# Low-rank weights in plain transfers, a third S2 slot, weight sums a unit earlier, products of I at the start, last quarter summed in SBUF

**Profile.** How to read it: one execution, slowest core, us unless ns; L and a number is a source line. 1 busy time by engine, 2 the same in 40 slices (tenths; PEclk the granted TensorE clock), 3 DMA queues, 4 the chain that set the end, 5 groups by cost and what they waited for, 6 DMA issues and landing times.

```text
span 1343.9 us, 15397 instructions
## 1 busy us (share of the span) xinstructions
PE 1296.3 (96%) x5684; PEld 1066.5 (79%) x5684; DVE 955.5 (71%) x1028; ACT 460.1 (34%) x543; POOL 155.2 (12%) x258
## 2 busy tenths in 40 slices
PE   7999999996999999989999999999999999999996
PEld 5888778885788888867888888888888888888785
DVE  5437676553676677766876966868898897778996
ACT  3332132221324432222232344333433345444451
POOL 3001200110013300001101100101100110100022
PEclk9999999997999999989999999999999999999999
DMA  9764986667999956848878664574875887867477
GB/s 350 284 195 159 308 267 224 224 216 195 300 353 301 276 210 221 183 173 304 305 271 290 247 222 154 156 244 142 227 250 188 336 267 218 228 172 243 103 207 169
DMA packets 90621, 315.28 MB, mean 235 GB/s; under 512 B 18980, under 2 KB 18980, under 8 KB 84148
## 3 DMA queue, kind: packets, MB, share of 16 engines
q1 hardware_dynamic: 59908, 243.30, 53.1%
q0 software_dynamic: 30640, 71.01, 19.9%
HBM read 212.44 MB, written 102.83 MB: 235 GB/s over the span
## 4 chain that ended last, share of the span: by engine, by line
PE 65%; DMA 13%; DVE 10%; issue 7%; ACT 2%; POOL 1%; POOLq 0%; SPq 0%; DVEq 0%; ACTq 0%
PE ps L2497 31%; PE ps L1337 26%; DMA stage_all<-lrw 4%; PE ps L1295 3%; DMA x_raw<-in_W 2%; PE ps L2453 2%; DMA w_raw<-w_sum 2%; PE ps L1253 1%; DVE xq L2233 1%; DMA lr_raw<-lrw 1%; DVE w_lo L973 1%; ACT w_hi L802 1%; DVE b_lo L2252 1%; DMA out_y<-stage_all 1%; DMA x_raw<-w_sum 1%
## 5 line engine op out<-in xcount | busy, mean ns | idle before, releaser
L1337 PE MATMUL ps<-b_hi,w_hi 128*128 128x512 f32 x888 | 348.4, 392 | 11.9 <-DVE w_lo L973 11.9
L1337 PE MATMUL ps<-b_lo,w_hi 128*128 128x512 f32 x888 | 347.3, 391 | 0.0
L1337 PE MATMUL ps<-b_hi,w_lo 128*128 128x512 f32 x888 | 346.9, 391 | 0.0
L2497 PE MATMUL ps<-b_hi,w_hi 128*128 128x512 f32 x784 | 305.7, 390 | 2.9 <-DVE w_lo L2246 1.4
L2497 PE MATMUL ps<-b_lo,w_hi 128*128 128x512 f32 x784 | 305.1, 389 | 0.0
L2497 PE MATMUL ps<-b_hi,w_lo 128*128 128x512 f32 x784 | 305.0, 389 | 0.0
L1337 PEld LDWEIGHTS ps<-b_hi,w_hi 128*128 128x128 f32 x888 | 167.7, 189 | 50.4 <-DVE w_lo L973 15.5
L1337 PEld LDWEIGHTS ps<-b_hi,w_lo 128*128 128x128 f32 x888 | 167.7, 189 | 35.3
L1337 PEld LDWEIGHTS ps<-b_lo,w_hi 128*128 128x128 f32 x888 | 167.7, 189 | 34.8
L2497 PEld LDWEIGHTS ps<-b_hi,w_hi 128*128 128x128 f32 x784 | 147.2, 188 | 35.5 <-DVE w_lo L2246 2.3
L2079 ACT CAST w_hi<-wq 128x1024 fp32r<-128x1024 f32 x98 | 103.3, 1054 | 209.4 <-PE ps L2497 196.5
(11 more groups left out here) (182 smaller groups left out, 1268.4 us busy)
## 6 DMA issues: line engine op xcount, KB each, us to landing
x_raw<-in_xT SPq DMA_DIRECT2D x56, 512.0 KB, 6.5
wq<-w_ops SPq DMA_DIRECT2D x28, 1024.0 KB, 5.0
w_raw<-in_W SPq DMA_DIRECT2D x55, 512.0 KB, 7.6
xq<-in_xT SPq DMA_DIRECT2D x44, 512.0 KB, 6.2
out_y<-stage POOLq DMA_DIRECT2D x39, 512.0 KB, 5.7
w_raw<-w_sum SPq DMA_DIRECT2D x25, 512.0 KB, 6.3
w_sum<-x_raw SPq DMA_DIRECT2D x24, 512.0 KB, 7.6
out_y<-stage_all POOLq DMA_DIRECT2D x48, 256.0 KB, 5.8
```

Of the source, the lines that this page charges most:

```text
L1337: last = pe.matmul(bank[:, :], w[n % 2][:, c, t * P:(t + 1) * P], x[:, 2 * j + c, :], start=(j == 0 and c == 0 and w is w_hi and x is b_hi ...
L2497: last = pe.matmul(out, w[:, h, c, col:col + P], b[x], start=(po in (Q1, Q2, Q5, Q3) and c == 0 and i == 0), stop=(c == 3 and i == 2), ski ...
```

**Old kernel.**

- time, median of 3 runs: 1344.02 us (1343.38 to 1344.32)
- time of the profiled execution: 1345.95 us
- its span: 1343.9 us
- TensorE busy: 1296.3 us (96%)
- VectorE, ScalarE, GpSimd busy: 955.5, 460.1, 155.2 us
- DMA: 315.28 MB, mean 235 GB/s
- first matmul starts at: 8.84 us
- matmuls in a full window of 32 us at granted clock 1.00: 143
- DMA share in the four windows of 32 us from 352 to 480 us: 0.94, 0.96, 1.01, 0.96

**Reference program.**

```python
def layer0(x, A, B, ids):                       # rank 16, 8 adapters
    Bx = einsum('bni,bri->bnr', x, B[ids])
    return einsum('bnr,bor->bno', Bx, A[ids])

def layer1(x, ids, W, lora_A, lora_B):          # rank 16, 16 adapters
    xr = einsum('bsi,bir->bsr', x, lora_A[ids])
    return einsum('bsi,io->bso', x, W) + einsum('bsr,bro->bso', xr, lora_B[ids])

x = x + layer0(x, L0_A, L0_B, ids0)
x = x + layer1(x, ids1, W, L1_A, L1_B)
```

**Modification.**

- `lr_raw` and `lr_more` are each loaded by four transfers of 32 rows, in place of one whose source is broadcast four times. Those of `lr_more` are issued by SyncE and no longer by GpSimd.
- S2 sums have three places in SBUF and not two (the third is `lr_raw`); the second tile of an S2 sum goes straight to the place of the sum, so the four `w_raw` tiles carry the first tiles only. `a0_late`, which shares the third place, waits for it.
- `w_add` runs two units ahead of use at the end of VectorE's work on a unit, where it ran one unit ahead at its beginning. The second tiles of F3 and F5 are asked for a unit earlier.
- TensorE begins with 16 products of the identity with itself, whose result is not used.
- The adapter ids are loaded from ScalarE's queue.
- The last quarter C21 of the last product: the `out_y` tiles that it is added to are loaded into SBUF some 10 units before the end, VectorE adds the PSUM bank to both targets, and SyncE stores both plainly. ScalarE's copies and GpSimd's accumulating stores for it are gone.

```diff
...
@@ -139,16 +139,7 @@
-    raw_of, raw_plan = {}, []
-    for n in range(PRODUCTS * UNITS):
-        p, o, u = at(n)
-        raw_of[n] = len(raw_plan)
-        raw_plan.append(n)
-        if o == P6:
-            raw_plan.append(n)
-    def main_raw(n):
-        return raw_of[n] % RAWS
+    FIRST = PRODUCTS * UNITS
@@ -299,7 +290,7 @@
-    s2 = [u3[:, 4 + 2 * i:6 + 2 * i, :] for i in range(2)]
+    s2 = [u3[:, 4 + 2 * i:6 + 2 * i, :] for i in range(2)] + [lr_raw[:, :].rearrange("p (c n) -> p c n", c=2)]
...
@@ -409,7 +401,7 @@
         if n // UNITS == P6:
-            return s2[n % 2]
+            return s2[n % UNITS % 3]
         if keep_use(n) is not None:
...
@@ -491,15 +483,9 @@
                     pool.wait_ge(*stage_free(stage_at["pst", h, g]))
-            pool.dma_start(lr_raw[:, :], lrw[2 * p + b, :, half * HD:(half + 1) * HD].unsqueeze(0)
-                           .broadcast_to([4, 2 * R, HD])).then_inc(lr_loaded, 16)
-            if (b, half) == (1, 0):
-                for s in range(2):
-                    last = max(k for k, (kind, q, _) in enumerate(stage_plan) if k % STAGES == s
-                               and (kind == "pst" or q < p or q == p and not (p and kind == "c21")))
-                    pool.wait_ge(*stage_free(last))
-                pool.dma_start(lr_more, lrw[2 * p + b, :, HD:D].unsqueeze(0).broadcast_to([4, 2 * R, HD])
-                               ).then_inc(lr_more_loaded, 16)
+            for c in range(4):
+                pool.dma_start(lr_raw[2 * R * c:2 * R * (c + 1), :], lrw[2 * p + b, :, half * HD:(half + 1) * HD]
+                               ).then_inc(lr_loaded, 16)
...
@@ -612,39 +600,30 @@
             sp.dma_start(x_raw[i][:, 2 * j:2 * j + 2, :], xT[2 * p + b, 2 * half + j // 2, :, j % 2, :, :]
                          ).then_inc(x_loaded[i][j], 16)
-        def raw_free(r):
-            n = raw_plan[r]
+        def raw_free(n):
             p, o, u = at(n)
-            if raw_of[n] == r:
-                if o == P1:
-                    sp.wait_ge(postsum_done, u + 1)
-                elif two_blocks(p, o):
-                    sp.wait_ge(presum_done, presums.index(n) + 1)
-                else:
-                    sp.wait_ge(w_ready, n + 1)
-            else:
+            if o == P1:
+                sp.wait_ge(postsum_done, u + 1)
+            elif two_blocks(p, o):
                 sp.wait_ge(presum_done, presums.index(n) + 1)
-        def load_raw(r):
-            n = raw_plan[r]
-            p, o, u = at(n)
-            if r >= RAWS:
-                raw_free(r - RAWS)
-            block = {P1: A11, P2: A12, P6: A22, P4: A22, P3: A12, P5: A21}.get(o)
-            kind = {P7: S3}.get(o)
-            if raw_of[n] != r:
-                block, kind = None, S3
-            if kind is None:
-                src = unit_of(W[block], u)
-            else:
-                sp.wait_ge(*sum_kept(kind, u))
-                src = unit_of(w_sum[kind], u)
-            sp.dma_start(w_raw[r % RAWS][:, :, :], src).then_inc(w_loaded[r % RAWS], 16)
+            else:
+                sp.wait_ge(w_ready, n + 1)
+        def load_raw(n):
+            _, o, u = at(n)
+            if n >= RAWS:
+                raw_free(n - RAWS)
+            if o == P7:
+                sp.wait_ge(*sum_kept(S3, u))
+                src = unit_of(w_sum[S3], u)
+            else:
+                src = unit_of(W[{P1: A11, P2: A12, P6: A22, P4: A22, P3: A12, P5: A21}[o]], u)
+            sp.dma_start(w_raw[n % RAWS][:, :, :], src).then_inc(w_loaded[n % RAWS], 16)
         def store_sum(kind, u):
             if kind == S2:
-                sp.dma_start(unit_of(w_sum[S2], u), s2[u % 2]).then_inc(s2_stored[u % 2], 16)
+                sp.dma_start(unit_of(w_sum[S2], u), s2[u % 3]).then_inc(s2_stored[u % 3], 16)
                 return
             sp.dma_start(unit_of(w_sum[S3], u), s3_tile(u)).then_inc(s3_stored[u % 4], 16)
@@ -662,6 +641,15 @@
         def load_second(n):
             _, o, u = at(n)
+            if o == P6:
+                if u < 2:
+                    sp.wait_ge(a1_ready, 2)
+                elif u > 2:
+                    sp.wait_ge(w_ready, n - 3 + 1)
+                    sp.wait_ge(s2_stored[u % 3], 16 * (u // 3))
+                sp.wait_ge(*sum_kept(S3, u))
+                sp.dma_start(w_tile(n)[:, :, :], unit_of(w_sum[S3], u)).then_inc(s2_loaded[u % 3], 16)
+                return
             use = keep_use(n)
             if use < 4:
                 sp.wait_ge(x_ready, 4 * P4 + use + 1)
@@ -691,6 +679,18 @@
+        def load_lr_more(i):
+            p, b, _, _ = lr_plan[i]
+            for g in range(2):
+                sp.wait_ge(*stage_free(stage_at["pst", 1, g]))
+            for s in range(2):
+                sp.wait_ge(*stage_free(max(k for k, (kind, q, _) in enumerate(stage_plan) if k % STAGES == s
+                                           and (kind == "pst" or q < p or q == p and not (p and kind == "c21")))))
+            for c in range(4):
+                sp.dma_start(lr_more[2 * R * c:2 * R * (c + 1), :], lrw[2 * p + b, :, HD:D]
+                             ).then_inc(lr_more_loaded, 16)
...
@@ -723,8 +723,6 @@
-        sp.dma_start(ids[:, 0, :], shared.ids0).then_inc(ids_loaded, 16)
-        sp.dma_start(ids[:, 1, :], shared.ids1).then_inc(ids_loaded, 16)
         load_x(0, X11, 0)
...
@@ -768,8 +764,11 @@
                 store_kept(n + 1)
+            for m in range(unit(0, P6, 0), unit(0, P7, 0)):
+                if n == (unit(0, P2, 3 + at(m)[2]) if at(m)[2] < 3 else m - 2):
+                    load_second(m)
             for m in range(unit(0, P3, 0), unit(1, P1, 0)):
-                if n == (unit(0, P4, 2) + keep_use(m) if keep_use(m) < 4 else m - 3):
+                if n == (unit(0, P4, 2) + keep_use(m) if keep_use(m) < 4 else m - 4):
                     load_second(m)
@@ -777,6 +776,8 @@
                 load_weights(n + 3)
+            if n in lr_load_at and lr_plan[lr_load_at[n]][1:3] == (1, 0):
+                load_lr_more(lr_load_at[n])
             for use in job_sums.get(n - 1, []):
...
@@ -894,8 +895,9 @@
-        w_split_first = -1
-        for n in range(w_split_first, LAST + 1):
+        act.dma_start(ids[:, 0, :], shared.ids0).then_inc(ids_loaded, 16)
+        act.dma_start(ids[:, 1, :], shared.ids1).then_inc(ids_loaded, 16)
+        for n in range(-1, LAST + 1):
             p, o, u = at(n)
@@ -948,15 +950,11 @@
             dve.wait_ge(*w_came(n))
             use = keep_use(n)
             if two_blocks(p, o):
-                r = raw_of[n] + 1
-                second = w_raw[r % RAWS] if use is None else raw
                 if use is None:
-                    dve.wait_ge(w_loaded[r % RAWS], 16 * (r // RAWS + 1))
+                    dve.wait_ge(s2_loaded[u % 3], 16 * (u // 3 + 1))
                 else:
                     dve.wait_ge(x_loaded[X21][use % 4], 16 * (use // 4 + 2))
-                if (p, o) == (0, P6) and u > 1:
-                    dve.wait_ge(s2_stored[u % 2], 16 * (u // 2))
-                last = dve.tensor_tensor(raw[:, :, :], w_raw[main_raw(n)][:, :, :], second[:, :, :],
+                last = dve.tensor_tensor(raw[:, :, :], w_raw[n % RAWS][:, :, :], raw[:, :, :],
                                          ALU.subtract if o == P3 else ALU.add)
                 if n not in begun:
                     last.then_inc(presum_done, 1)
...
@@ -1162,8 +1160,8 @@
             if n < LAST:
-                if n + 1 in presums:
-                    w_add(n + 1)
+                if n < 0:
+                    w_add(0)
                 if ends_p5:
@@ -1225,9 +1223,9 @@
                 add_last(at(n - 1)[0], at(n - 1)[2])
-            if n < 0 or n == LAST:
+            if n == LAST:
                 continue
-            if u in (3, 7):
+            if n >= 0 and u in (3, 7):
                 if P1 < o < P5:
@@ -1238,6 +1236,8 @@
                 late_t2(late_t2_at[n])
+            if n + 2 in presums:
+                w_add(n + 2)
@@ -1316,6 +1316,13 @@
+        def wake():
+            pe.wait_ge(eye_done, 2)
+            for _ in range(16):
+                pe.matmul(j_ps[:, 0:P], eye[:, :], eye[:, :], start=True, stop=True)
+        wake()
         for n in range(LAST):
...
@@ -1899,14 +1913,6 @@
-        def store_last(t):
-            g, m = GROUP[M5][C21], 4 * (C21 // 2) + 8
-            pool.wait_ge(*quarter_done(M5, C21, t))
-            pool.wait_ge(stage_stored[GROUP[M7][C21]][1], 16 * stage_stores(M7, C21, 1))
-            pool.dma_start(y_at(batch(1, C21 % 2), m + t)[:, t % 2, :], stage[:, g, t, :], accum_op=ALU.add
-                           ).then_inc(stage_stored[g][1], 16)
...
@@ -2019,6 +2021,13 @@
                 src = t2_kept[c, :, j, :, :]
             sp.dma_start(tmp[e % TMPS][:, :, :], src).then_inc(tmp_loaded[e % TMPS], 16)
+        def load_u3(h):
+            i = U3_TMPS[h]
+            sp.wait_ge(*tmp_free(max(range(i, len(tmp_plan), TMPS))))
```

(127 more changed lines are left out.)

**Estimate beforehand.** TensorE, busy 96% of the span, was taken to bound the kernel. Gains of 16 + 4 + 3 + 3 = 26 us, with 4 given back, led to a forecast of 1322 us, range 1312 to 1333.

**After the run.** The kernel now needs 1.5% less time.

| | before | after |
|---|---|---|
| time, median | 1343.7 us (1340.41 to 1344.32) | 1323.34 us (1319.42 to 1323.78) |
| ratio, with its 95% interval | | 0.9847 [0.9822, 0.9872] |
| span of the profiled execution | 1343.9 us | 1321.4 us |
| TensorE busy | 1296.3 us (96%) | 1299.6 us (98%) |

The time fell by 20.4 us, and the span of the profiled execution by 22.5. To see where, the span is cut at five landmarks of TensorE that both kernels have: the last `p_mm` of P2, the first `p_mm` of P7, the last `p_mm` of P4, the first matmul of the second part (batches 4 to 7), and the last matmul. Each is the start of a matmul in the trace. The four kernels of the experiments stand in the same table; all columns but the first are lengths, in us. The column of P6 holds its eight units and the first of P7, nine times 24 matmuls, which take 49.0 us without a wait.

The account below looks back on a forecast made before the run.

Parts of the forecast that it names:

- The broadcast transfers: Low-rank weight loads: four plain transfers take 10 to 14 us each instead of 22.35 and 25.27, winning 16 us of waits.
- The second wait: TensorE's 6.4 us wait for `w_lo`, from the second broadcast use holding VectorE 25.27 us; claimed to go with plain transfers.
- The clock: Matmuls in the two stretches with the long waits ran at a lower granted clock, costing 4.9 us; 4 counted as won.
- Sums a unit ahead should return 3: Seven other `w_lo` waits, 5.5 us, mostly S2 and F3 sums: a third slot and earlier sums return 3 us.
- way to a slower kernel: SyncE's in-order queue stops for stored sums, tiles come late, P3 and P5 waits exceed the gain: near 1350 us; slower 0.04.
- The start gives 0: Start: products of I save at most about 2 us, but a transfer they do not hasten ends the `in_stk` wait: 0.
- The end: Last window, 11.2 us without matmuls: plain stores from SBUF instead of an accumulating one return 3 us.
- The 4 us given back for colliding loads: From 352 to 480 us the DMA share stays above 0.9, so moved-up loads collide there, costing 4 us.

**Why the prediction was right, and which terms were not.**

The forecast was 1322 us, and 1323.34 was measured. The main cause was named rightly: each of the late low-rank weights was read by one transfer with a broadcast source, and plain transfers alone, put into the kernel before, made the stretch behind them 20.0 us shorter, of 26.4 with the whole change. That the sum agreed so closely is luck. The prediction counted 26 us won and gave 4 back. In the traces the parts that won gave 32.0 us, 10 more than that net 22, and two losses that it did not have, 5.1 us in the product P6 and 4.2 at the start, took 9.3 back.

**The broadcast transfers were the main cause.** The prediction said that the weights `lr_raw` and `lr_more` came late because each was read by one transfer with a broadcast source, and that four plain transfers would win 16 us of waits and 4 us of clock. The stretch from the product P3 to the first matmul of the second part (batches 4 to 7) became 26.4 us shorter, and TensorE's wait for `lr_w` fell from 11.7 to 0.4 us. Two runs show that the form did it: with plain transfers alone, on the same queue, the kernel before fell to 0.9897 of its time [0.9862, 0.9931], and its stretch by 20.0 us; with the broadcast put back into the changed kernel, on the new queues, the 11.9 us wait returned and the time was 0.9979 [0.9958, 1.0]. In the first four batches the broadcasts of 512 KB landed 11.4 to 25.3 us after their issue in the two kernels with them; a set of four plain transfers was complete 4.4 to 12.6 us after its first issue in the others. With the broadcast put back, the DMA share fell to 0.26 from 330 to 334 us, about 4 of 16 engines, while one of these transfers, with its 4 copies, was under way and TensorE waited for it. The Trainium skill, "DMA: Bandwidth & Descriptors", section "Rules for kernel authors", says that a leading broadcast of c copies confines a transfer to at most c DMA engines, and to put a dimension that is a multiple of 16 outermost. The trace agrees as far as that share of 0.26 goes, but no run here shows the engines of one transfer apart, nor the split into four without the change of layout.

**The second wait has two remedies.** The prediction put the 6.4 us wait for `w_lo` at 583 us down to the same broadcast, in its second use of 25.27 us. It goes with plain transfers alone, but it also stays away with the broadcast put back in the changed kernel, where SyncE issues `lr_more`: there VectorE waited 4.0 us for the weights and not 11.6, with the same work in the same order around it. That share of the gain belongs to either; no run changed the queue alone.

**The clock was sized too carefully.** The prediction counted 4 of 4.9 us of slower matmuls behind the two waits. Both windows run at clock 1.00 after the change, so nothing of the 4.9 is left. The prediction also expected 10 to 14 us for each set of four transfers and so kept 2 us of the first wait; the two sets behind that wait took 6.1 and 8.0 us, and 0.4 us of it stayed.

**"Sums a unit ahead should return 3" held in half and failed in P6.** The prediction counted 3 of 5.5 us of smaller waits for `w_lo`. Those behind P3, 3.0 us besides the wait of 6.4, fell to 0.4, and did so with the broadcast put back too; with plain transfers alone 3.1 us of waits for `w_lo` stayed there. In P6, the other half, the change lost 5.1 us (from the end of P2 to the end of the first unit of P7 it took 57.9 us and not 52.8). A third place and an earlier sum do not help as long as SyncE, in its order, asks for the second tile of a sum only after the sum before it is made and its store issued: load, sum and store issue follow one another, 6 to 8 us a round against 5.44 us of matmuls. Before the change the second tiles were asked for ahead of that wait, through the four `w_raw` places. With the load moved ahead of the wait in SyncE's stream, the stretch took 49.2 us, 8.7 less, and the kernel 0.9814 of the time of before [0.9785, 0.9843]. The prediction read the third slot as the limit. It did name, as its way to a slower kernel, that SyncE's queue stops at a wait and later tiles come late, but looked for it in P3 and P5; it came in P6.

**"The start gives 0" failed.** P2 ended 4.2 us later. The prediction said that the wait for `in_stk` ends by a transfer that the products of I do not hasten, and counted nothing; it overlooked that the ids, which GpSimd's gathers wait for, went to another queue. Issued by ScalarE beside the first large loads of SyncE they landed at 4.73 us and not at 2.49, GpSimd's gathers moved by 2.2 us, and TensorE waited 3.9 us for `a_lo`. With the ids put back ahead of the large loads, P2 ended 2.3 to 3.5 us earlier than in the kernels with them on ScalarE's queue, but still 1.9 us later than before the change; what holds the rest is open. The products of I did what the prediction allowed them, at most 2 us: the first 24 matmuls took 5.7 us and not 7.8. With a start 0.6 us earlier the first unit ended 2.8 us earlier (13.87 and not 16.64 us), and the waits behind it took that back.

**The end returned more than forecast.** The prediction counted 3 us; from the last matmul to the end it is 4.8 us and not 10.4, so 5.6 were won. All kernels with the plain last stores have 4.8 to 4.9, the two with accumulating stores have 9.8 and 10.4. This is read from the traces; no run undid this part alone.

**The 4 us given back for colliding loads were not needed.** Between P3 and the second part no wait of TensorE of over 0.4 us is left. The DMA share in the four windows from 352 to 480 us is 1.01, 1.02, 0.97 and 0.82, where it was 0.94, 0.96, 1.01 and 0.96: higher at first, and lower at the end. New waits in P3 and P5 through SyncE's queue, the prediction's strongest way to a slower kernel, did not come.

In sum: 26.4 us from P3 to the second part and 5.6 at the end won, 4.2 to the end of P2 and 5.1 in P6 lost, and 0.2 lost in the rest: 22.5 us of span.

**What to carry to other kernels.**

A load whose source is broadcast in its outermost dimension is worth writing as several plain transfers: here the loads that TensorE or VectorE waited for took 22.4 and 25.3 us in one form and 6.1 and 10.3 in the other. When a buffer or a sum is moved a step ahead, follow the whole chain that feeds it in the order of the issuing queue; one wait placed before the load can undo the extra buffer, as it did in P6. A tiny load that all gathers wait for belongs ahead of the large loads; at the head of another queue, beside them, it landed 2.2 us later here.

**What the runs showed of the hardware that was not expected.**

A load of a few bytes issued by ScalarE at 0.93 us, while SyncE issued 512 KB loads, landed 3.26 us after its second part was issued at 1.47; at the head of SyncE's queue it took 1.15 us. The first 16 matmuls of the kernel before took 5.96 us, where 16 took 3.75 after the products of I, though the granted clock is 1.00 in both. The granted clock fell without a long pause: in the changed kernel with the ids on SyncE's queue TensorE waited 1.4, 0.4, 0.7 and 2.0 us between the products of I and 23 us, and the windows from 20 to 28 us show 0.89 and 0.68, with 14 matmuls in 4 us of full work. In the kernel before, with one wait of 1.2 us after its first matmul, the clock is 1.00 in all windows up to 32 us.
